# First batch's score maxima and key turning moved from the attention stage into the query projection

## The edit

The seven query groups of batch 0 are made inside the projection, one product of 500 keys at a time with a reduction of its own, group i-2 during pair i; a last reduction over three gives the negated maxima. The first query group of batch 1 and the row of batch 0 are made at the projection's end. In layer 0, batch 0's keys are turned in pair 1 and batch 1's in pairs 2 to 4; in layers 1 and 3 keys of both batches, and batch 0's low keys, values and queries, are loaded in the projection. The order of heads in q becomes pair by pair (with `net.m` to match), so that a group of queries is complete early. The loops over pairs are unrolled, and `ps_q` has one bank in layers 1 and 3. `attend` begins with the second query group of batch 1 and the scores.

```diff
 class FirstBatch:
+    def product(self, pe, n, bank):
+        j, c = n // 3, n % 3
+        self.nc.tensor.matmul(bank[:, 0:MC], self.net.q[:, 0, j * P:(j + 1) * P], self.keys[0][:, c * MC:(c + 1) * MC],
+                              start=True, stop=True).then_inc(self.part_mm, 1)
+
+    def maximum(self, dve, n, bank):
+        dve.wait_ge(self.part_mm, n + 1)
+        self.nc.vector.tensor_reduce(self.part[:, n // 3, n % 3:n % 3 + 1], bank[:, 0:MC], AX.X, ALU.max).then_inc(self.part_done, 1)
+
+    def negate(self, dve):
+        dve.wait_ge(self.part_done, 3 * TT)
+        self.nc.vector.tensor_reduce(self.neg_max[0][:], self.part[:], AX.X, ALU.max, negate=True).then_inc(self.neg_done, 1)
+
+    def next_products(self, pe, banks):
+        for c in range(3):
+            last = self.nc.tensor.matmul(banks[:, c, 0:MC], self.net.q[:, 1, 0:P], self.keys[1][:, c * MC:(c + 1) * MC],
+                                         start=True, stop=True)
+        last.then_inc(self.next_mm, 1)
+
+    def next_maximum(self, dve, banks):
+        dve.wait_ge(self.next_mm, 1)
+        self.nc.vector.tensor_reduce(self.neg_max[1][:, 0:1], banks[:, :, 0:MC], AX.XY, ALU.max, negate=True).then_inc(self.next_done, 1)
...
 def project_queries
-        def over_pairs(eng, project):
-
-            project(0, 0, 1, first=True)
-            with eng.Fori(0, HP // 2 - 1) as it:
-                project(2 * it + 1, 1, it + 2)
-                project(2 * it + 2, 0, it + 2)
-            project(HP - 1, 1, None)
+        def over_pairs(project):
+
+            for i in range(HP):
+                project(i, i % 2, (i + 1) // 2 + 1 if i + 1 < HP else None, first=(i == 0))
...
+            def part(j, c):
+
+                if rotation and j == -1:
+                    if c:
+                        pe.wait_ge(rotation.low_done, c)
+                    rotation.turn(pe, 0, c, ps_m)
+                if j < 0:
+                    return
+                n = 3 * j + c
+                if rotation and c == 0:
+                    pe.wait_ge(rotation.low_done, 3 + min(j, 3))
+                elif n == 0:
+                    pe.wait_ge(first_batch.keys_in[0], 32)
+                if c == 0:
+                    pe.wait_ge(low_done, 2 * first_batch.last_pair(j) + 3)
+                if j < TT - 1 and n:
+                    pe.wait_ge(first_batch.part_done, n)
+                first_batch.product(pe, n, part_banks[n])
...
+            def last_parts():
+
+                pe.wait_ge(m_out, HP + 1)
+                part(TT - 1, 0)
+                part(TT - 1, 1)
+                if not rotation:
+                    pe.wait_ge(first_batch.keys_in[1], 32)
+                pe.wait_ge(first_batch.part_done, 3 * (TT - 1))
+                first_batch.next_products(pe, ps_three)
+                pe.wait_ge(first_batch.part_done, 3 * TT - 2)
+                part(TT - 1, 2)
...
                     if not first:
                         final(i - 1, 1 - par, 1)
+                    part(i - 2, 0)
                     big(i, par, 1)
                     if more:
                         fold_weights(pe, i + 1, 1 - par)
+                    part(i - 2, 1)
                     big(i, par, 2)
                     final(i, par, 0)
+                    part(i - 2, 2)
                     big(i, par, 3)
                     if not more:
+                        last_parts()
                         final(i, par, 1)
+                        first_batch.row(pe, ps_row)
                 else:
                     if more:
                         turn_weights(pe, i + 1, 1 - par, nth)
                     direct(i, par, 0)
+                    part(i - 2, 0)
                     if more:
                         fold_weights(pe, i + 1, 1 - par)
                     direct(i, par, 1)
+                    part(i - 2, 1)
                     if more:
                         fold_all(pe, i + 1, 1 - par)
+                    part(i - 2, 2)
+                    next_turn(i)
+                    if not more:
+                        last_parts()
+                        pe.wait_ge(first_batch.next_done, 1)
+                        first_batch.row(pe, ps_row)
...
             def project(i, par, nth, first=False):  # VectorE
                     if more:
                         dve_prep(dve, i + 1, 1 - par, 0)
+                    part(i - 2, 0)
                     rotate(i, 1)
                     if not first:
                         low(i - 1, 1)
+                    part(i - 2, 1)
                     rotate(i, 2)
                     if more:
                         dve_prep(dve, i + 1, 1 - par, 2)
-                    rotate(i, 3)
-                    low(i, 0)
-                    if not more:
+                        part(i - 2, 2)
+                        rotate(i, 3)
+                        low(i, 0)
+                    else:
+                        low(i, 0)
+                        part(i - 2, 2)
+                        rotate(i, 3)
+                        last_parts()
                         low(i, 1)
...
 def attend
-            for j in range(NM):
-                maxima(0, j)
-            if rotation:
-                pe.wait_ge(max_done, NM - 1)
-                for g in range(3):
-                    rotation.turn(pe, 1, g, first_bank(1, g))
-            maxima(1, 0)
-            max_row(0)
             maxima(1, 1)
-            pe.wait_ge(ones_set, NL)
             for b in range(B):
...
-            row(0)
+            nc.scalar.activation(raw[1][0:1, 0:1], net.eps[0:1, 0:1], ACT.Exp)
```

More of the change, by code:

```diff
@@ L178, with __init__ @@
 class FirstBatch:
-    def __init__(self, net, ctx, tag):
-        self.net = net
+    LOADED = 6 * 2 * S
+    def __init__(self, net, ctx, tag, loads):
+        self.net, self.nc, self.loads = net, net.nc, loads
         sb, _, sem = phase_tools(net, ctx, tag + "first")
-        self.keys, self.values = sb("keys", [P, L], F32R), sb("values", [KP, NK, DC])
-        self.keys_in, self.values_in = sem("keys_in"), sem("values_in")
-    def load(self, sp):
-        for rows in (slice(0, DC), slice(DC, P)):
-            sp.dma_start(self.keys[rows].bitcast(F32), self.net.kv_high[0]).then_inc(self.keys_in, 16)
-        sp.dma_start(self.values[:], self.net.kv_rows[0]).then_inc(self.values_in, 16)
+        self.keys = [sb(f"keys{i}", [P, L], F32R) for i in (0, 1)]
+        self.low = [sb(f"low{i}", [DC + 1, L], F32R) for i in range(1 if loads else 2)]
+        if loads:
+            self.values, self.q_max = sb("values", [KP, NK, DC]), sb("q_max", [DC + 1, NQ], F32R)[:]
+        else:
+            self.q_max = net.h_high[0:DC + 1, 0, :]
+        self.part, self.neg_max = sb("part", [P, TT, 3]), [sb(f"neg_max{i}", [P, TT], F32R) for i in (0, 1)]
+        self.keys_in, self.rest_in, self.max_in = [sem("keys_in0"), sem("keys_in1")], sem("rest_in"), sem("max_in")
+        self.part_mm, self.part_done, self.neg_done = sem("part_mm"), sem("part_done"), sem("neg_done")
+        self.next_mm, self.next_done = sem("next_mm"), sem("next_done")
+        self.row_mm, self.row_done, self.ones_set = sem("row_mm"), sem("row_done"), sem("ones_set")
@@ new lines, in load, with keys, load_queries @@
+    def load(self, sp):
+        def keys(b):
+            for rows in (slice(0, DC), slice(DC, P)):
+                sp.dma_start(self.keys[b][rows].bitcast(F32), self.net.kv_high[b]).then_inc(self.keys_in[b], 16)
+        keys(0)
+        sp.dma_start(self.low[0][0:DC].bitcast(F32), self.net.kv_low[0]).then_inc(self.rest_in, 16)
+        sp.dma_start(self.values[:], self.net.kv_rows[0]).then_inc(self.rest_in, 16)
+        keys(1)
+    def load_queries(self, sp, columns):
+        sp.dma_start(self.q_max[0:DC, columns].bitcast(F32), self.net.q[0:DC, 0, columns].bitcast(F32)).then_inc(self.max_in, 16)
@@ new lines, in fill_ones, with last_pair @@
+    def fill_ones(self, pool):
+        for i, low in enumerate(self.low):
+            self.nc.gpsimd.memset(low[DC:DC + 1, :].bitcast(F32), 1.0).then_inc(self.ones_set, 1)
+            pool.wait_ge(self.ones_set, i + 1)
+    @staticmethod
+    def last_pair(j):
+        return ((j + 1) * P - 1) // (2 * S)
+    def product(self, pe, n, bank):
+        j, c = n // 3, n % 3
+        self.nc.tensor.matmul(bank[:, 0:MC], self.net.q[:, 0, j * P:(j + 1) * P], self.keys[0][:, c * MC:(c + 1) * MC],
+                              start=True, stop=True).then_inc(self.part_mm, 1)
@@ new lines, in next_maximum, with row @@
+    def next_maximum(self, dve, banks):
+        dve.wait_ge(self.next_mm, 1)
+        self.nc.vector.tensor_reduce(self.neg_max[1][:, 0:1], banks[:, :, 0:MC], AX.XY, ALU.max, negate=True).then_inc(self.next_done, 1)
+    def row(self, pe, banks):
+        pe.wait_ge(self.neg_done, 1)
+        for j in range(TT):
+            last = self.nc.tensor.matmul(banks[0:1, j // 4, (j % 4) * P:(j % 4 + 1) * P], self.neg_max[0][:, j:j + 1],
+                                         self.net.ident_r[:], start=True, stop=True)
```

(101 more changed lines are left out.)

64 lines of the change are left out of this document (33 added, 31 removed).

## What the kernel has to compute

```python
q_hk = (hidden_q @ Wq.T).reshape(b, s, H, K)
q_big = jnp.einsum('bshk,hkq->bshq', q_hk, w_kc_q)
# layers 1 and 3: q_big = _apply_rope(q_big, sin_q, cos_q)
kv_rope = kv_c * cos[None] + _rotate_half(kv_c) * sin[None]
q_r = jnp.einsum('bshq,hqr->bhsr', q_big, W_qr)
k_r = jnp.einsum('bld,hdr->bhlr', kv_rope, W_kr)
scores = jnp.einsum('bhsr,bhlr->bhsl', q_r, k_r)
attn = jax.nn.softmax(scores, axis=-1)
ctx_c = jnp.einsum('bhsl,bld->bhsd', attn, kv_rope)
ctx_lat = jnp.einsum('bhsd,hkd->bshk', ctx_c, w_kc_kv)
out = ctx_lat.reshape(b, s, H * K) @ Wo.T
```

## Where the time went without the edit

| | |
|---|---|
| time, median of 3 (lowest to highest) | 2532.04 us (2527.24 to 2532.68) |
| profiled execution, its span | 2528.56 us, 2526.8 us |
| TensorE / VectorE / ScalarE / GpSimd busy | 2326.3 / 1537.9 / 1075.5 / 1291.7 us |
| VectorE reduction of 1500 keys for 128 queries | x327, mean 1717 ns |
| TensorE product 128 x 500 for the maxima | x747, mean 417 ns |
| load of one batch's queries, issue to landing | 2.8 us |
| 12 transposes of a batch's keys at half clock (layer 0, 107.44 us) | 2.68 us |

### One profiled run, no edit

One profiled execution on the slowest core, in us unless ns is written; L12 is line 12 of the kernel. 1 busy time (PEld: TensorE's weight loads), 2 busy tenths in 40 slices (PEclk: granted clock), 3 DMA queues, 4 the chain that ended last, 5 costly groups with the idle time before them and its releaser, 6 DMA issues. The chain is left out here.

```text
span 2526.8 us, 34893 instructions
## 1 busy us (share of the span) xinstructions
PE 2326.3 (92%) x11959; PEld 1666.0 (66%) x11959; DVE 1537.9 (61%) x1759; ACT 1075.5 (43%) x2118; POOL 1291.7 (51%) x746
## 2 busy tenths in 40 slices
PE   7899999995899989989999987987898999999878
PEld 5666666654799976556666655776664666666568
DVE  3468888855344447756776754553676667767334
ACT  3456555551444422235545441244221545454345
POOL 0077887870233325547777760012343777777313
PEclk9899999997899999979999997898997999999979
DMA  4222222201344431132323201003222223231023
GB/s 125 69 69 57 69 69 61 63 16 28 101 112 117 115 87 48 33 78 60 81 57 84 58 16 25 1 18 106 55 62 50 57 65 76 57 85 45 1 92 106
DMA packets 139330, 162.47 MB, mean 64 GB/s; under 512 B 68566, under 2 KB 111728, under 8 KB 139200
## 3 DMA queue, kind: packets, MB, share of 16 engines
q1 hardware_dynamic: 139200, 160.78, 25.4%
HBM read 130.06 MB, written 19.66 MB: 59 GB/s over the span
## 5 line engine op out<-in xcount | busy, mean ns | idle before, releaser
L988 DVE TENSOR_REDUCE L_neg_max<-L_ps_max 128x1 fp32r<-128x1500 f32 x327 | 561.6, 1717 | 304.4 <-PE L_ps_max L822 302.0
L1063 POOL TENSOR_TENSOR L_total<-L_total,L_prob 125x896 f32<-125x896 f32 x288 | 621.8, 2159 | 40.8 <-POOL L_total L1063 0.4
L946 ACT ACTIVATE L_prob<-L_ps_s 125x448 f32<-125x448 f32 x864 | 400.5, 561 | 315.9 <-PE L_ps_s L856 315.5
L854 PE MATMUL L_ps_s<-L_q,L_k_all 128*125 128x448 f32 x864 | 319.1, 369 | 0.0
L1063 POOL TENSOR_TENSOR L_total<-L_prob 125x896 f32<-125x896 f32 x48 | 109.3, 2277 | 287.0 <-ACT L_prob L946 287.0
L822 PE MATMUL L_ps_max<-L_k_all,L_q 128*128 128x500 f32 x747 | 229.7, 417 | 12.3 <-DVE L_neg_max L988 8.3
L856 PE MATMUL L_ps_s<-net_h_high,L_k_low 65*125 65x448 f32 x624 | 229.2, 367 | 0.0
L1063 POOL TENSOR_TENSOR L_total<-L_total,net_hT 125x896 f32<-125x896 f32 x96 | 209.0, 2177 | 13.7 <-ACT L_prob L946 0.9
L822 PEld LDWEIGHTS L_ps_max<-L_k_all,L_q 128*128 128x128 f32 x747 | 134.9, 194 | 107.1 <-issue 77.0
L856 PE MATMUL L_ps_s<-net_h_high,net_h_low 65*125 65x448 f32 x528 | 197.4, 374 | 0.0
L1529 POOL TENSOR_TENSOR L0f_hid<-L0f_prod,L0f_gate 128x448 f32<-128x448 f32 x72 | 89.4, 1246 | 209.0 <-DVE L0f_prod L1501 209.0
(11 more groups left out here) (440 smaller groups left out, 4719.7 us busy)
## 6 DMA issues: line engine op xcount, KB each, us to landing
L0f_gate<-gates SPq DMA_DIRECT2D x72, 224.0 KB, 3.7
L_k_all<-kv_high SPq DMA_DIRECT2D x40, 375.0 KB, 6.8
net_h_high<-L_q SPq DMA_DIRECT2D x48, 224.0 KB, 2.8
L3f_gate<-gates SPq DMA_DIRECT2D x16, 448.0 KB, 3.8
net_cT<-in_L_xattn_Wq SPq DMA_DIRECT2D x24, 256.0 KB, 2.8
net_cT<-in_L_xattn_Wo SPq DMA_DIRECT2D x48, 128.0 KB, 2.3
rope_raw<-in_ctx SPq DMA_DIRECT2D x16, 375.0 KB
kv_rows<-rope_kv SPq DMA_DIRECT2D x16, 375.0 KB
```

Of the source, the lines that this page charges most:

```text
L854: nc.tensor.matmul(ps_s[0:KP, (n - 1) % 4, 0:CH], k_all[b % 3][:, t * KP:(t + 1) * KP], net.q[:, b, c * CH:(c + 1) * CH], start=True, stop ...
L946: nc.scalar.activation(prob[(TL * b + t) % NP][:, c * CH:(c + 1) * CH], ps_s[0:KP, (halves(b, t, c) - 1) % 4, 0:CH], ACT.Exp).then_inc(exp ...
L988: nc.vector.tensor_reduce(neg_max[b % 2][:, j:j + 1], three, AX.XY, ALU.max, negate=True).then_inc(max_done, 1)
L1063: nc.gpsimd.tensor_tensor(total[b % 2][:], prob[TL * b % NP] if t == 1 else total[b % 2][:], prob[(TL * b + t) % NP], ALU.add).then_inc(po ...
```

## Measured

Change in run time: -0.85%.

The changed kernel takes 2510.38 us (median of 4, 2507.73 to 2513.19), the kernel before 2532.36, timed beside it. The ratio is 0.9915, 95% interval 0.9896 to 0.9935: 21.5 us faster, 16.5 to 26. The profiled execution took 2510.7 us, its span is 2508.9; 17.9 us under the span of before, whose profiled execution (2528.56) was one of the quicker ones.

A forecast was written before the change was run, and what follows sets the result against it. TensorE was taken as the projection's limit (busy 128 of 135 us, in layer 0 68 of 74). Gains of 10.5 us for each of layers 1 and 3 and 6.5 for layer 0, 27.5 off 2532.0, gave 2505 us, range 2496 to 2517.

The forecast's parts named there:

- 10.5 were forecast for each of layers 1 and 3: Layers 1 and 3: 16 us saved ahead of the first score less 5.5 spent, 10.5 us a layer, 21 for both.
- 6.5 for layer 0: Layer 0: 15 us saved by an earlier first score, 8.5 spent in the projection, 6.5 us gained.
- The forecast for this saving: Layers 1 and 3, before the first score: it comes near 1082.5 instead of 1098.4 us, 16 us saved.
- The price in the projection: Layers 1 and 3: products about 4.5 us on TensorE, stalls about 1, reductions fit VectorE's gaps; 5.5 us spent.
- The strongest way to the other side: Projections: each of 18 reductions delays TensorE by 0.6 us, projections grow 16 to 20; about 2538 us, slower 0.02.
- 8.5 us of growth of the projection: Layer 0's projection: 18 products (4.5 us) and 24 transposes (about 3 at full clock), with stalls 8 to 9 us.
- 12 us from its last low half to the first score: Layer 0's end: reductions 5 us, row and copy 2, stage change 2, load of first batch's queries 3.

## Looking back

### Why the prediction was nearly right, and where it was not

The forecast was 2505 us, 27.5 us less than before, in a range of 2496 to 2517; measured were 2510.4 us, 21.5 less (16.5 to 26). Of the 27.5 us, 10.5 were forecast for each of layers 1 and 3 and 6.5 for layer 0.

- **The main cause of the gain is the stretch ahead of the first score in layers 1 and 3**, where eight maxima of 1500 keys and the row ran with nothing beside them. With the change in those two layers alone the kernel was 16 us faster (12 to 20). The maxima now run inside the projection, and from its last large product to the first score layer 1 took 13.0 us instead of 28.0, layer 3 13.1 instead of 28.3. The forecast for this saving was 16 us, the traces show 15. After what the projection pays, they give 8.8 and 10.8 us for the two layers, where 10.5 each were forecast.
- **The price in the projection was sized well.** Forecast were 5.5 us for each of layers 1 and 3, for products that land on a full TensorE and reductions that fit in VectorE's gaps. The projections grew by 5.5 and 4.4 us from first to last large product. With 12 of the 18 products and reductions left out they were 3.3 and 1.6 us shorter, where reductions that delayed TensorE in full would have given 11. The strongest way to the other side, in which each reduction does so and the time is about 2538 us, did not happen.
- **One detail at the end of the projection was missed.** In layer 1 the last eight products of q took 3.25 us instead of 2.15. TensorE had waited 1.69 us for a reduction and 1.21 us for GpSimd right before, and the window 1084 to 1090 us was granted 0.50 of full clock (1.2 GHz). That costs 1.1 us. The Trainium skill, page "TensorE: Matmul & The Clock Gate", section "What's actually happening", has the array at 1.2 GHz after idleness and at 2.4 GHz after sustained work; the granted 0.50 is that lower level.
- **The step that failed is the 6.5 us of layer 0, taken as kept once the first score comes earlier.** The first score did come 5.8 us earlier, and 6.4 in the kernel with layer 0 alone changed. But with layer 0 alone changed the time fell by only 1.5 us (between 4 faster and 1 slower), and the layer ended 4.4 us earlier. The forecast ended at the first score and did not ask what else had used the stretch: the six stores of the first two batches' rows and keys, 2.25 MB, had drained there. Now they stand right ahead of the context of batch 3 (the keys' input, which GpSimd rotates between its sums), which lands 10 to 11 us after its request, and GpSimd waits 3.4 to 5.2 us for it. In the trace after the change TensorE stood 4.74 us for it and then ran at half clock, and batch 0 took 43.8 us instead of 36.1. With that load put ahead of the key stores GpSimd did not wait, and batch 0 took 35.9 us, so the cause of the wait is shown.
- **What the wait costs in the median, and what layer 0 gives in all, is not settled.** With layer 0 alone changed the wait cost batch 0 1.7 us (37.6 instead of 35.9), and moving the load gained 0.8 us by the ratios (0.9994 to 0.9991), inside the intervals. The trace with layer 0 alone changed ends that layer at 573.6 us, 4.4 us earlier than before, and its whole span is only 1.8 us shorter; the other 2.6 went in stages whose code is the same. Such stages differ between the traces by more than that: from layer 1's output product to layer 3's projection the kernels took 269.8 to 277.3 us with the same code there. Each kernel has one trace, so whether that comes with the program or with the execution is not shown. Beside changed layers 1 and 3 the times say something else: with layer 0 changed and the load first the kernel took 2510.26 us, with layer 0 as before 2519.03, 8.8 us more. What stands between these figures is left open.
- **Layer 0's first score came where it was forecast by luck in part.** Forecast were 126.5 us, from 8.5 us of growth of the projection and 12 us from its last low half to the first score; it came at 127.1. But the projection grew by 11.3 us (its last low half ended at 116.9 instead of 105.6), and the end took 10.2 us. One term was 2.8 us too small, the other about 2 us too large. Two waits in the projection had not been seen. GpSimd's two fills of the rows of ones, 1.34 us each, delay the rotated rows, behind which the queue holds the third pair's weights, and TensorE waits 2.3 us for these; with the fills later it waited 0.33. And the turning of batch 1's keys waits three times 1.28 us for the reduction that frees its bank; with two thirds of the reductions left out these three waits were gone.

### What to carry to other kernels

Work without company ahead of a steady loop is worth moving into a stage where another engine is the limit: charge the products at their full-clock spacing and the reductions at nothing as long as their engine has gaps, and check that with the busy time of both. The exception is work that needs the bank which such a reduction frees: here three key turnings waited 1.28 us each. But when such a stretch is shortened, list the transfers that had drained in it: they will stand in front of the first load that the loop waits for, and the order of issue is then worth a look. Read a gain in more than one trace before it is booked: four traces with the same code up to layer 0's first score have it at 126.5 to 129.7 us, a spread of 3.2 us, and the waits removed here were 1.3 to 5.2 us long.

### What was not expected of the hardware

- The time of one program goes with the mean granted clock of its execution: 23 runs of the kernel before, timed together, went from 2525.61 us at 0.941 to 2537.21 at 0.936. Which of the two brings the other about is not shown. With differences of a few us a single trace proves the place of a wait and not its price.
- Three waits of the same 1.28 us of TensorE, each at the end of a pair and with much the same work around them, had different ends: behind that at 78.06 us the next four transposes took 0.96 us and the granted clock from 78 to 80 us was 0.55, behind those at 66.77 and 90.88 they took 0.62 us each time at a granted 1.00.

```profile
66.77 0.62 PE L159 MATMUL L0p_ps_m<-net_ident,rope_kv 125*64 125x125 f32 x4 [1.28 <-DVE L0first_part L228]
...
78.06 0.96 PE L159 MATMUL L0p_ps_m<-net_ident,rope_kv 125*64 125x125 f32 x4 [1.28 <-DVE L0first_part L228]
...
90.88 0.62 PE L159 MATMUL L0p_ps_m<-net_ident,rope_kv 125*64 125x125 f32 x4 [1.28 <-DVE L0first_part L228]
```

- The issue of a transfer itself took longer right behind the stores: the request for the context took 0.28 us in the kernel before, 0.26 with the load first, and 2.19 behind the stores (1.71 to 2.19 in four traces).
